# Decoder on one core: 16-bit smoothed mix and input scales on GpSimd in layer 1's cross attention, experts of layer 3 in column groups

### What is the reference?

```python
def _div_clamp_fp8(x, scale):
    y = jnp.clip(x / scale, -FP8_MAX, FP8_MAX)          # 448
    y = y.astype(jnp.bfloat16).astype(jnp.float32)
    return y.astype(jnp.float8_e4m3fn).astype(jnp.float32)

def _fp8_linear_pertensor(x, wq, w_scale, in_scale):
    xq = _div_clamp_fp8(x, in_scale)
    return jnp.einsum('bsi,oi->bso', xq * in_scale, wq) * w_scale

def _gqa(q, k, v):
    p = jax.nn.softmax(jnp.einsum('bsghd,btgd->bghst', q, k) * scale, axis=-1)
    return jnp.einsum('bghst,btgd->bsghd', p, v)
```

### What was edited?

In layer 1's cross attention the clip of the smoothed mix reads and writes 16-bit values in place (`yc`) and comes after the next maxima; the shift and the four input scales (`y4`, now 16 bits) are computed by GpSimd; the product `make_v(3)` and the scores of the first group stand ahead of the last three transposes, and ScalarE takes the exponentials one transposed group earlier. In layer 3 the tokens of four experts are stationary, each in 32 columns of the array, and the gate and up weights, now side by side in one tile, stream past; their result has tokens on the partitions, so it is transposed (`turn`) and copied by ScalarE before the down product, whose result VectorE copies.

```diff
-        y4 = PT[:, :, :].rearrange("p a (i n) -> p (a i) n", i=2)
+        y4 = PT[:, 0, :].bitcast(BF16).rearrange("p (i n) -> p i n", i=4)
...
+                pe.wait_ge(v_ready.sem, v_ready.after(b, 1))
+                make_v(3)
+                score(0)
                 flip(NG - 3)
-                score(0)
                 score(1)
                 flip(NG - 2)
                 flip(NG - 1)
-                pe.wait_ge(v_ready.sem, v_ready.after(b, 1))
-                make_v(3)
...
                 turn_hat(NG - 3)
+                exponentials(0)
                 turn_hat(NG - 2)
-                exponentials(0)
+                exponentials(1)
                 turn_hat(NG - 1)
-                exponentials(1)
...
+            def shift_x(b):
+                pool.wait_ge(x_scaled.sem, x_scaled.after(b))
+                step(pool.tensor_tensor(kit.xn[:, :], kit.xn[:, :], lnb[:, :], ALU.add))
+                pool.tensor_tensor(y4, kit.xn[:, :].unsqueeze(1).to_broadcast([128, 4, D]), in_inv[:, :, :],
+                                   ALU.mult).then_inc(y4_ready.sem, 1)
...
-                step(dve.tensor_tensor(kit.xn[:, :], kit.xn[:, :], lnb[:, :], ALU.add))
-                step(dve.tensor_tensor(y4, kit.xn[:, :].unsqueeze(1).to_broadcast([128, 4, D]), in_inv[:, :, :], ALU.mult))
...
-                    dve.tensor_tensor(cat[:, :].rearrange("p (h k) -> p h k", h=4), mix_bank[m % 2][:, :].rearrange("p (h k) -> p h k", h=4),
+                    dve.tensor_tensor(yc[:, 0:512].rearrange("p (h k) -> p h k", h=4), mix_bank[m % 2][:, :].rearrange("p (h k) -> p h k", h=4),
                                       smooth[:, 4 * m:4 * m + 4].unsqueeze(2).to_broadcast([128, 4, 128]), ALU.mult).then_inc(o_read.sem, 1)
                     dve.wait_ge(o_read.sem, o_read.after(b, m + 1))
-                    step(dve.tensor_scalar(yc[:, 0:512], cat[:, :], E4M3_TOP, -E4M3_TOP, ALU.min, ALU.max))
 
                 def quantize(m):
+                    step(dve.tensor_scalar(yc[:, 0:512], yc[:, 0:512], E4M3_TOP, -E4M3_TOP, ALU.min, ALU.max))
                     if m >= 3:
                         dve.wait_ge(left.sem, left.after(b, m - 2))
...
-                    for s, w in enumerate((wg, wu)):
-                        for f, (f0, fn) in enumerate(((0, 128), (128, F1))):
-                            for j in range(PER):
-                                col = (2 * s + f) * 128 + j * CAP
-                                at = (g * PER + j) * CAP
-                                for k in range(C):
-                                    last = pe.matmul(hidden_bank[g % 2][0:fn, col:col + CAP], w[:, g % SLOTS, j, k, f0:f0 + fn],
-                                                     xeT[:, k, at:at + CAP], start=(k == 0), stop=(k == C - 1))
+                    for k in range(C):
+                        for j in range(PER):
+                            at = (g * PER + j) * CAP
+                            last = pe.matmul(hidden_bank[g % 2][j * CAP:(j + 1) * CAP, 0:2 * F], xeT[:, k, at:at + CAP],
+                                             wgu[:, g % SLOTS, j, k, :, :].rearrange("p n f -> p (n f)"),
+                                             start=(k == 0), stop=(k == C - 1), tile_position=(0, j * CAP))
                     last.then_inc(made, 1)
...
+                def turn(g):
                     pe.wait_ge(gu_ready, g + 1)
+                    if g >= 2:
+                        pe.wait_ge(guT_ready, g - 1)
+                    turn_tensor(kit, pe, turn_bank[g % 2], gu[:, g % 2, :], 2).then_inc(gu_turned, 1)
...
+                pe.wait_ge(cleared, 1)
+                hidden(0)
+                hidden(1)
+                for g in range(GROUPS):
+                    turn(g)
+                    if g + 2 < GROUPS:
+                        hidden(g + 2)
+                    down(g)
...
-                    act.activation(act_g[:, g % 2, 0, :], hidden_bank[g % 2][:, 0:128], ACT.Silu)
-                    act.activation(act_g[0:F1, g % 2, 1, :], hidden_bank[g % 2][0:F1, 128:256], ACT.Silu).then_inc(silu_ready, 1)
+                    act.activation(act_g[:, g % 2, :], hidden_bank[g % 2][:, 0:F], ACT.Silu).then_inc(silu_ready, 1)
...
+                    act.copy(guT[:, g % 2, :, :], turn_bank[g % 2][:, 0:256]).then_inc(guT_ready, 1)
```

More of the change, by code:

```diff
@@ L3077, in L1_xattn @@
         P, PT = square, ph.sb("PT", [128, 2, 512])
-        y4 = PT[:, :, :].rearrange("p a (i n) -> p (a i) n", i=2)
+        y4 = PT[:, 0, :].bitcast(BF16).rearrange("p (i n) -> p i n", i=4)
         table = ph.sb("table", [128, 1])
         total = ph.sb("total", [128, 2 * NH])
-        cat, catb = ph.sb("cat", [128, 512]), ph.sb("catb", [128, 3, 512], BF16)
-        dve_own = ph.sem("dve_own")
+        catb = ph.sb("catb", [128, 3, 512], BF16)
+        dve_own, pool_own = ph.sem("dve_own"), ph.sem("pool_own")
+        x_scaled, y4_ready = ph.batch_sem("x_scaled"), ph.batch_sem("y4_ready")
         batch_loaded = ph.batch_sem("batch_loaded", 16)
@@ L3325, in _, with share @@
         def _(pool):
-            with pool.Fori(0, B) as b:
+            step = Steps(pool, pool_own)
+            def shift_x(b):
[3 more added lines that the diff above has]
+                                   ALU.mult).then_inc(y4_ready.sem, 1)
+            def share(b, m):
+                pool.wait_ge(inv_ready.sem, inv_ready.after(b, m + 1))
+                rows = P[:, m % 3, :].rearrange("p (h k) -> p h k", h=4)
+                pool.tensor_tensor(rows, rows, total[:, 4 * m:4 * m + 4].unsqueeze(2).to_broadcast([128, 4, 128]),
+                                   ALU.mult).then_inc(shared.sem, 1)
+            step.restart()
+            shift_x(0)
+            with pool.Fori(0, B - 1) as b:
+                step.restart()
+                shift_x(b + 1)
                 for m in range(MG):
[L3328 to L3331, removed]
+                    share(b, m)
+            for m in range(MG):
+                share(B - 1, m)
         @block.vector
@@ L3341, in scale_x, with to_e4m3, from_clipped @@
                     step(norm_vector(kit, dve, b, kit.xn[:, :]))
-                step(dve.scalar_tensor_tensor(kit.xn[:, :], kit.xn[:, :], rms[:, bass.ds(b, 1)], lnw[:, :], ALU.mult, ALU.mult))
-                step(dve.tensor_tensor(kit.xn[:, :], kit.xn[:, :], lnb[:, :], ALU.add))
-                step(dve.tensor_tensor(y4, kit.xn[:, :].unsqueeze(1).to_broadcast([128, 4, D]), in_inv[:, :, :], ALU.mult))
[L3346 to L3351, removed]
+                dve.scalar_tensor_tensor(kit.xn[:, :], kit.xn[:, :], rms[:, bass.ds(b, 1)], lnw[:, :], ALU.mult, ALU.mult).then_inc(x_scaled.sem, 1)
+            def to_e4m3(out, wide, n):
+                step(dve.tensor_scalar(yc[:, 0:n], wide, E4M3_TOP, -E4M3_TOP, ALU.min, ALU.max))
+                return from_clipped(out, yc[:, 0:n], n)
+            def from_clipped(out, clipped, n):
+                power, both = grid[:, 0:n], sums[:, 0:n]
+                step(dve.tensor_scalar(power.bitcast(U16), clipped.bitcast(U16), 0x7F80, None, ALU.bitwise_and))
+                step(dve.tensor_scalar(power.bitcast(U16), power.bitcast(U16), E4M3_LOW_BITS, E4M3_GRID_BITS, ALU.max, ALU.add))
+                step(dve.tensor_tensor(both, clipped, power, ALU.add))
+                return dve.tensor_tensor(out, both, power, ALU.subtract)
             def round_x(b):
-                step(dve.tensor_scalar(yc[:, 0:4 * D], flat(y4), E4M3_TOP, -E4M3_TOP, ALU.min, ALU.max))
-                from_clipped(flat(yb[:, :, :]), 4 * D).then_inc(xq_ready.sem, 1)
+                dve.wait_ge(y4_ready.sem, y4_ready.after(b))
+                to_e4m3(flat(yb[:, :, :]), flat(y4), 4 * D).then_inc(xq_ready.sem, 1)
                 dve.wait_ge(xq_ready.sem, xq_ready.after(b))
@@ L3398, in scale_out @@
                     dve.wait_ge(mixed.sem, mixed.after(b, m + 1))
-                    dve.tensor_tensor(cat[:, :].rearrange("p (h k) -> p h k", h=4), mix_bank[m % 2][:, :].rearrange("p (h k) -> p h k", h=4),
+                    dve.tensor_tensor(yc[:, 0:512].rearrange("p (h k) -> p h k", h=4), mix_bank[m % 2][:, :].rearrange("p (h k) -> p h k", h=4),
                                       smooth[:, 4 * m:4 * m + 4].unsqueeze(2).to_broadcast([128, 4, 128]), ALU.mult).then_inc(o_read.sem, 1)
                     dve.wait_ge(o_read.sem, o_read.after(b, m + 1))
-                    step(dve.tensor_scalar(yc[:, 0:512], cat[:, :], E4M3_TOP, -E4M3_TOP, ALU.min, ALU.max))
                 def quantize(m):
+                    step(dve.tensor_scalar(yc[:, 0:512], yc[:, 0:512], E4M3_TOP, -E4M3_TOP, ALU.min, ALU.max))
                     if m >= 3:
                         dve.wait_ge(left.sem, left.after(b, m - 2))
-                    from_clipped(catb[:, m % 3, :], 512).then_inc(cat_ready.sem, 1)
+                    from_clipped(catb[:, m % 3, :], yc[:, 0:512], 512).then_inc(cat_ready.sem, 1)
                     dve.wait_ge(cat_ready.sem, cat_ready.after(b, m + 1))
@@ L3487, in L3_ffn @@
```

(57 more changed lines are left out.)

### What does the profiler show before the change?

One profiled execution on the slowest core, in us unless ns is written; L12 is line 12 of the kernel. 1 busy time (PEld: TensorE's weight loads), 2 busy tenths in 40 slices (PEclk: granted clock), 3 DMA queues, 4 the chain that ended last, 5 costly groups with the idle time before them and its releaser, 6 DMA issues. The chain is left out here.

```text
span 3984.3 us, 77894 instructions
## 1 busy us (share of the span) xinstructions
PE 3303.0 (83%) x28864; PEld 2369.1 (59%) x28864; DVE 2550.1 (64%) x6580; ACT 1598.0 (40%) x3845; POOL 301.1 (8%) x321
## 2 busy tenths in 40 slices
PE   7899999544687988988989883879977898778899
PEld 6565665211564656656556561658877776645788
DVE  6555555688686777767767767768871487475133
ACT  2244444477243555555555551334332344210011
POOL 3000000000330101101011010001000000000000
PEclk9899999655797999999999995988779999888699
DMA  2000000000400000000000003000000000150100
GB/s 93 29 22 16 22 22 7 1 0 0 144 11 4 1 1 3 1 3 1 1 3 1 1 2 91 1 8 14 16 6 0 1 0 1 36 145 26 39 11 11
DMA packets 89575, 79.10 MB, mean 20 GB/s; under 512 B 16640, under 2 KB 82752, under 8 KB 88896
## 3 DMA queue, kind: packets, MB, share of 16 engines
q1 hardware_dynamic: 88208, 75.57, 6.4%
q10 hardware_dynamic: 1200, 1.11, 0.1%
HBM read 74.57 MB, written 2.10 MB: 19 GB/s over the span
## 5 line engine op out<-in xcount | busy, mean ns | idle before, releaser
L3116 PE MATMUL bank<-L1w_w,L1x_xqT 128*128 128x512 f32 x640 | 303.6, 598 | 2.1 <-DVE L1x_xqT L3360 2.1
L1046 DVE TENSOR_REDUCE L0x_top<-bank 128x4 f32<-128x512 f32 x256 | 159.3, 684 | 105.1 <-PE bank L972 102.0
L1031 ACT ACTIVATE L0x_P<-bank,L0x_level 128x512 f32<-128x512 f32 x256 | 155.1, 688 | 157.1 <-PE bank L992 157.1
L3366 DVE TENSOR_REDUCE L1x_ssq<-L1x_square 128x4 f32<-128x512 f32 x192 | 131.6, 685 | 133.9 <-ACT L1x_square L3243 125.7
L3330 POOL TENSOR_TENSOR L1x_square<-L1x_square,L1x_total 128x512 f32<-128x512 f32 x128 | 133.2, 1041 | 1073.4 <-DVE L1x_total L3395 1073.4
L3265 ACT ACTIVATE L1x_square<-bank,L1x_top 128x128 f32<-128x128 f32 x512 | 182.0, 376 | 19.7 <-DVE L1x_top L3389 19.7
L3177 PE MATMUL bank<-L1w_wp,L1x_catb 128*128 128x256 bf16 x1536 | 188.4, 273 | 0.3 <-DVE L1x_catb L3351 0.3
L3243 ACT ACTIVATE L1x_square<-bank 128x512 f32<-128x512 f32 x192 | 114.9, 599 | 164.4 <-PE bank L3116 164.4
L3116 PEld LDWEIGHTS bank<-L1w_w,L1x_xqT 128*128 128x128 f32 x640 | 115.3, 192 | 99.4 <-issue 91.6
L888 DVE TENSOR_TENSOR x_sb<-x_sb,bank 128x256 f32 (+1 forms) x112 | 47.0, 420 | 197.3 <-PE bank L208 187.5
L3177 PEld LDWEIGHTS bank<-L1w_wp,L1x_catb 128*128 128x128 bf16 x1536 | 150.2, 98 | 35.4 <-issue 17.1
(11 more groups left out here) (650 smaller groups left out, 7915.8 us busy)
## 6 DMA issues: line engine op xcount, KB each, us to landing
L0x_mask<-in_maskrows SPq DMA_DIRECT2D x16, 512.0 KB, 3.3
L3w_wg<-in_L_ffn_Wg SPq DMA_DIRECT2D x8, 704.0 KB, 8.2
L3w_wu<-in_L_ffn_Wu SPq DMA_DIRECT2D x8, 704.0 KB, 9.7
L1a_wp_quarter<-in_L_xattn_wproj SPq DMA_DIRECT2D x4, 1024.0 KB, 6.1
L3x_ctxT<-in_ctxT SPq DMA_DIRECT2D x32, 128.0 KB, 2.1
L3w_wd<-in_L_ffn_Wd SPq DMA_DIRECT2D x8, 512.0 KB, 8.7
L0x_ctxT<-in_ctxT SPq DMA_DIRECT2D x16, 128.0 KB, 2.9
L1w_w<-in_L_xattn_wq SPq DMA_DIRECT2D x1, 2048.0 KB, 10.4
```

The costliest lines, as they stand in the source:

```text
L1031: act.activation(self.P[:, i % 2, r, :], self.work_bank[r][:, :], ACT.Exp, bias=self.level[:, :]).then_inc(self.p_ready.sem, 1)
L1046: dve.tensor_reduce(self.top[:, s, 16 * c + 4 * r:16 * c + 4 * r + 4], self.work_bank[r][:, :].rearrange("p (h k) -> p h k", h=4), X, ALU.max,
L3116: last = pe.matmul(made_bank[n % 4][:, :], inputs(SOURCE[n], k), w[:, k, 4 * n:4 * n + 4, :], start=(k == 0), stop=(k == C - 1))
```

### How long did it take before?

| | us |
|---|---|
| measured time, median of 3 runs | 3984.92 (3978.76 to 3985.75) |
| profiled execution, its own time | 3986.08 |
| its span | 3984.3 |
| TensorE busy | 3303.0 (83%) |
| VectorE busy | 2550.1 (64%) |
| ScalarE busy | 1598.0 (40%) |
| GpSimd busy | 301.1 (8%) |

### Did it help?

Run time went down by 2.5%.

The changed kernel takes 3882.52 us (median of 4 executions, 3879.13 to 3886.33) beside 3982.24 us for the kernel before: a ratio of 0.975, 95% interval 0.9733 to 0.9767, 99.7 us off. The forecast was 3900 us, 3868 to 3932.

A forecast was written before the change was run, and what follows sets the result against it. TensorE was taken to bound the experts and to be busy almost throughout the cross attention. Experts 50 us and cross attention 35 us (2.2 us a batch) made 85 us off: 3900 us, between 3868 and 3932, faster 0.96.

The forecast's parts named there:

- Experts: Layer 3's eight expert groups: each falls from 11.8 to 5.0 us, the eight from 94 to about 42 us, 50 us off.
- The alternative that wide passes overlap less: Layer 3's experts: if the wide passes overlap less, they give 38 us; no chance of its own given.
- Cross attention: Layer 1's cross attention: only TensorE's waits can be won, 2.2 us a batch over 16 batches, 35 us.
- The order: Cross attention: third value product fills the 1.78 us wait; input's transpose about 1 us sooner, chain behind it 0.9 us a batch.
- The scales: Cross attention: shift and scales leave VectorE, whose lateness cost TensorE 0.46 us; with smaller waits, 0.6 us a batch.
- The clip in 16 bits: Mixing loop: saves VectorE 0.2 us a turn, TensorE passes on 0.1 to 0.15, some 0.7 us over the turns.
- The low clock behind the long wait: Cross attention: four transposes after the long wait took 1.12 us, clock low behind an idle stretch; expected to stay.
- The way to the other side: Denser work is granted less clock, 5.5 us more passes a batch at low level: 85 us given back, 3988 us; slower 0.02.

### Why was the prediction right, and which of its terms were not?

**The main cause.** The kernel went from 3982.24 to 3882.52 us, and two thirds of that come from the experts: with the experts' part alone on the old kernel the time was 3918.44 us, 65.5 us off. The gate and up weights had been loaded into TensorE as stationary tiles, 64 passes a group with 32 columns streaming through each; now the tokens are stationary and 16 passes stream 352 columns of weights in four column groups, which run side by side almost fully. A group fell from 11.8 to 2.55 us. Two things did that. The first is the smaller number of passes. The second is the clock: before, TensorE was busy 91.45 of the stage's 92 us and was granted 0.52 of its clock; after, 0.93. With eight wide products in front of the old experts the clock was high at first, and the first group's gate and up product took 5.36 us against 9.94 us at the low level; then the clock fell to 0.50 under uninterrupted narrow passes. With wide products within the groups as well the clock stayed at 1.00, and a group's own work took 6.18 us, 50 us for eight. By these figures about 41 of the stage's 68 us are clock (91.5 to 50) and about 27 are passes (50 to 23); the split is an estimate, the fall of the clock and what it costs are measured.

**Experts, forecast 50 us, measured 65.5 us.** The direction held, and fewer, wider passes are a real part of it, with the copies mostly hidden behind them. The forecast had no term for the clock of this stage, and the size was too small. It scaled the down product's 1.94 us by 352 / 256 to 2.7 us for the new product, kept 1.94 us for the down product, added 0.4 us for the transpose and came to 5.0 us a group. The 1.94 us had been taken in a stretch at the low clock; nothing in the forecast asked for the clock of the row that it scaled. In the changed kernel the down product takes 1.05 us and the new one starts 1.21 us ahead of it, both about half of what was put down; the transpose takes 0.36 us, as forecast. The alternative that wide passes overlap less, 38 us, did not happen: 16 of them take 1.21 us, the time of about four.

**Cross attention, forecast 35 us, measured 34 us** (99.7 less 65.5; its stretch in the profile is 33.9 us shorter). The sum was right, its terms less so, and that their errors cancel is luck. Alone on the old kernel, the new order gave some 20 us, the scales on GpSimd 11 us and the 16-bit mix 10 us. Read from traces with the clock at its high level, a batch gains 1.45, 0.28 and 0.64 us from them, where 0.9, 0.6 and 0.7 us had been forecast.

- The order: the third value product fills the 1.78 us wait before the last transposes, and all of it and a little more, 2.01 us, is gone from that part of the batch. The forecast let the input's transpose, and the chain of VectorE and GpSimd behind it, come only 0.9 us sooner. Something is given back, but later: the first five turns of the mixing loop (a turn is the work on one group of four heads) are together 0.56 us longer, with a wait of 0.49 us for ScalarE's copy that was not there before and one of 0.81 us for GpSimd in place of 0.52.
- The scales: they took away the 0.46 us wait, and a wait of 0.23 us came up at another transpose. 0.28 us a batch was left, not 0.6.
- The clip in 16 bits: 0.64 us over turns 2 to 5, as forecast. Its new place behind the maxima is hardly part of it: put back ahead of them, still in 16 bits, it lengthened these turns by 0.08 us and left the time at 3883.65 us.

**The low clock behind the long wait was forecast to stay, and did**, but not in every batch. The wait of 2.52 us before the first transpose of the probabilities is as long as before, and the first turn of the mixing loop, right behind it, is 0.9 to 1.3 us longer in some batches: 8 of 15 before, 9 of 15 after, 1 of 15 with the scales alone on GpSimd. That is in good part why the parts are worth some 20, 11 and 10 us in time and 1.45, 0.28 and 0.64 us in a batch: GpSimd's part alone owes more to the missing long turns (seven fewer) than to the wait that it removes (15 times 0.28 us). With the wait filled by unused products, no first turn was long and the kernel took 3870.5 us. Why one kernel has long turns in half of its batches and another in one was not settled.

**The way to the other side**, denser work that costs clock, did not happen: in the cross attention the granted clock was 0.98 before and 0.98 after, and in the experts it rose.

### What carries over to other kernels?

Before scaling a row, read the granted clock of its stretch; a row taken at half clock made the forecast of the denser products here twice too long. A stretch in which TensorE is busy all the time can still be at the low clock, as here with 32 columns a pass: with the small operand stationary and the wide one streaming, both the number of passes and the clock improved. Where TensorE must wait in every turn of a loop, unused products in the wait can be worth more than they cost: 12 us here.

### What did the runs show of the hardware that I had not expected?

- These narrow passes did not hold the clock. With 128 stationary columns and 32 streaming ones, TensorE went from 1.00 to 0.50 while busy 4.00 of 4.00 us, and stayed low over nearly all of the rest of the stage. The Trainium skill, "TensorE: Matmul & The Clock Gate", Part 1, says that the throttled clock is the default and that activity releases it. By that rule a stage that is 99% busy (91.45 of 92 us) should be at the high level; the trace shows 0.52.
- With products of 512 columns between the narrow ones both levels seem to be able to last: low throughout in one traced execution (4026.04 us) that began low, high in the traced windows when eight wide products led the stage (3976.85 us). That the 63.6 us between the two executions of the first of these is the clock fits the length of a group at either level (17.25 and 9.21 us, 64 us for eight) but was not traced.
- Four column groups of 32-bit passes overlapped almost fully: 16 passes of 352 columns took 1.21 us, where one takes 0.295 us by the 0.43 us of a pass of 512 columns, 3.9 times as fast, whether neighbours shared a group or not. The Trainium skill, "TensorE: Matmul & The Clock Gate", Part 3, gives 2.38 times for three column tiles; four gave about 3.9 times here.
- A narrow 32-bit pass cost as much as one four times as wide. At the high clock 16 passes of 32 columns with 128 stationary ones took 1.70 us (3684.64 to 3686.34 with the wide products in place), 0.11 us each, and the transposes' passes of 128 columns take 0.11 us each too (0.43 us for four, 1903.55 to 1903.98 in the changed kernel).
- GpSimd took 2.35 us for the product that took VectorE 1.23 us, and cost nothing, since VectorE came for the result only 1.8 us after it was there (1890.32 and 1892.11).
